# A gated cross-attention block on one core: the softmax maxima turned by VectorE and DMAs, and one stretch of 64-row products a pair

## The chip, the core and the metric

The kernel runs on one NeuronCore of one Trainium2 chip. The metric is the device time of one launch in microseconds (us). Three runs of the kernel before took 507.63, 507.86 and 507.89 us, so its median is 507.86 us. The engines are TensorE (PE in the profile, with its weight loads as PEld), VectorE (DVE), ScalarE (ACT), GpSimd (POOL) and SyncE (SP), which here only issues DMAs.

## The reference, cut to what matters

Eight sequences of 256 tokens with 128 features go through a cross-attention to a context of 256 tokens and 128 learned memory keys, and then through a mixture of eight experts. The change touches the attention:

```python
q = (layernorm(x) @ wq_w + wq_b)            # 16 heads of 64
k_ext = concat([ctx @ wk_w + wk_b, mk])     # 256 context keys and 128 memory keys
v_ext = concat([ctx @ wv_w + wv_b, mv])
scores = einsum('bhsd,bhtd->bhst', q, k) / sqrt(64)
attn = softmax(scores, axis=-1)
out = einsum('bhst,bhtd->bhsd', attn, v) @ wo_w + wo_b
x = x + tanh(g_xattn) * out                 # then layernorm, router, experts, residual
```

## The kernel before, in words

**Work units.** The 2048 tokens are cut into 4 blocks of 512 tokens (two sequences), and the 16 heads into 8 pairs of heads. That makes 32 units, numbered 0 to 31 and called pairs here; the attention handles one pair after the other. Behind the last pair come the experts: 56 chunks of 128 hidden features, each with a gate, an up and a down product.

**What one pair needs.** Each matrix is held as a rounded high part and the rest (low part), and a product is three products of parts. The steps, with the letters that the kernel's order tables use:

- Q, K (`project`, L546) and V (`values`, L559): projections, products over all 128 rows of the array. ScalarE takes the high part out of PSUM, VectorE the low part (L1029, L1034), and VectorE takes out V (L1047).
- M (`scores`, L574): scores with the queries as rows, four chunks of 128 queries, two heads side by side, each product over 64 rows of the array. They serve the maximum alone. VectorE reduces each chunk to the negative maximum (`maximum`, L1056) into `nmax`.
- N (`shifts`, L585): four products with the identity turn `nmax` from columns into rows; ScalarE copies the rows to `shift` (`shift_out`, L848).
- S (`scores_t`): scores with the keys as rows, three parts of 128 keys (part 0 the memory keys, L604; parts 1 and 2 the context's, L614), over 64 rows. Each part starts with two products of `top_row` and `shift` (L600) that subtract the maxima. ScalarE takes the exponential (`exps`, L862, letter E) into `probs`.
- A (`weigh`, L630 and L637): the probabilities times the values, two heads in two halves of the array's columns (128x64); ScalarE copies the result out of `bank_o` (L869, letter T on ScalarE).
- D on GpSimd (`add_keys`, L1331 and L1335): two additions that sum the three parts of the probabilities; P on TensorE (`sum_keys`, L651) sums them over the keys for two pairs at a time, and the first addition of an even pair waits for the P of the two pairs before. Then, for every four pairs, VectorE inverts the sums in eight pieces (R, L1067), SP spreads them over partitions by two DMAs a pair (`broadcast`, L452), and GpSimd normalises (C, L1341) and, after a ScalarE copy (H, L874), takes the low part (B, L1345).
- O (L663) projects four pairs back; Z, L and G belong to the residual, the second layer norm and the router of a block.

**Order.** Every engine runs its instructions in program order. The order is written out by hand: the tables `PE_TURN`, `ACT_TURN`, `DVE_TURN` and `POOL_TURN` give each kind of step a position in units of one period (one pair), `FIRST_*`, `LAST_*` and `LATE_*` override single steps, and `turns` (L137) sorts them. `F0` and `FT` place the experts' chunks on the same axis. SP's order is a plain loop over groups of four pairs (L473). In a steady period TensorE's order before is: S.0 S.1 M.0 M.1 (of the next pair), A.0 to A.2 (of the pair before), P in every second period, M.2 M.3, S.2, V, N, Q, then what the period has of O, Z, L, G or context and input turns, then K.

**PSUM.** Three double banks (`double[0]` to `double[2]`), `bank_o` and `bank_s`. `S_DOUBLE` and `M_DOUBLE` (L293) say which double bank a part of S or a chunk of M takes. A step waits for whoever empties the bank's last user (`left`, L328).

**Two bands of storage.** `probs` has two slots, one for even and one for odd pairs; `o_raw` has six.

## Time and profile before

| | us |
|---|---|
| median of three runs | 507.86 |
| the profiled execution | 509.5 |
| its span, first to last instruction | 507.6 |

| engine | busy us | share of the span |
|---|---|---|
| PE (matmuls) | 491.7 | 97% |
| PEld (weight loads) | 352.9 | 70% |
| POOL | 355.6 | 70% |
| DVE | 349.8 | 69% |
| ACT | 289.2 | 57% |

The mean granted clock of TensorE is 0.997 of full speed. In the rows further down, a timeline row has the start, the time until the end of the last instruction merged into it, the engine, the source line, the operation, what it writes and reads, shapes and a count. Matmuls are pipelined, so the end of one overlaps the start of the next: what a step costs TensorE is the distance between the starts of two rows, not the sum of durations.

### The profile page before, as it was taken

How to read it: one execution, taken by the hardware profiler on the slowest of the kernel's cores; microseconds unless marked ns; L12 is line 12 of the kernel's file. 1: busy time of each engine (PE TensorE's matmuls, PEld its weight loads, DVE VectorE, ACT ScalarE, POOL GpSimd, SP SyncE). 2: the span in 40 equal slices, each digit the busy share in tenths (PEclk: the TensorE clock that was granted, in tenths of full speed). 3: DMA queues.
4: the chain of work that ended last, by engine and by line, in shares of the span. 5: the costliest groups of instructions: out<-in, count | busy, mean ns of one | idle time of the engine just before them, and what ended most of it. 6: DMA issues, size and time to landing. Idle time of an engine off the chain costs nothing.

```text
span 507.6 us, 9325 instructions
## 1 busy us (share of the span) xinstructions
PE 491.7 (97%) x3463; PEld 352.9 (70%) x3467; DVE 349.8 (69%) x628; ACT 289.2 (57%) x429; POOL 355.6 (70%) x280
## 2 busy tenths in 40 slices
PE   7899999999999999999999999999999999998997
PEld 5666766667676666767666676767667777787885
DVE  3665668557566765766785577777989769668762
ACT  3454556554673655566465655655676674465553
POOL 3263657794498579749866993984999786865663
PEclk9899999999999999999999999999999999999999
DMA  8600000500320150041007303203700610000000
GB/s 289 174 0 2 2 1 9 77 0 1 52 34 2 13 71 1 1 58 28 1 3 133 93 1 47 37 3 49 113 1 1 77 29 0 1 21 1 1 23 21
DMA packets 19517, 18.66 MB, mean 37 GB/s; under 512 B 3224, under 2 KB 14608, under 8 KB 19472
## 3 DMA queue, kind: packets, MB, share of 16 engines
q1 hardware_dynamic: 18272, 15.95, 18.3%
q10 hardware_dynamic: 1200, 2.12, 1.3%
q8 instruction: 28, 0.46, 0.4%
q14 instruction: 17, 0.14, 0.1%
HBM read 8.62 MB, written 1.05 MB: 19 GB/s over the span
## 4 chain that ended last, share of the span: by engine, by line
PE 80%; DVE 7%; DMA 4%; issue 3%; ACT 3%; POOL 1%; SPq 0%; DVEq 0%; ACTq 0%; POOLq 0%
PE double L700 11%; PE bank_o L637 10%; PE double L546 8%; PE double L614 8%; PE double L574 7%; PE bank_o L630 6%; PE double L559 5%; PE bank_o L724 5%; PE double L600 5%; PE double L604 4%; PE bank_o L663 3%; PE bank_s L651 3%; DMA probs<-in_L_xattn_mk 2%; PE double L585 2%; DMA r_bc<-recip 2%
## 5 line engine op out<-in xcount | busy, mean ns | idle before, releaser
L1056 DVE TENSOR_REDUCE nmax<-double 128x2 fp32r<-128x768 f32 x128 | 116.5, 952 | 60.4 <-PE double L574 60.4
L862 ACT ACTIVATE probs<-double 128x1024 f32<-128x1024 f32 x96 | 95.9, 1025 | 41.8 <-PE double L614 31.9
L1331 POOL TENSOR_TENSOR psum_keys<-probs 128x1024 f32<-128x1024 f32 x32 | 76.3, 2385 | 34.1 <-PE bank_s L651 17.3
L1335 POOL TENSOR_TENSOR psum_keys<-psum_keys,probs 128x1024 f32<-128x1024 f32 x32 | 76.8, 2401 | 21.3 <-ACT probs L862 18.2
L1380 POOL TENSOR_TENSOR qk<-ffn_work,qk 128x512 fp32r<-128x512 f32 x42 | 54.5, 1301 | 25.2 <-ACT qk L937 25.0
L1341 POOL TENSOR_TENSOR o_raw<-o_raw,r_bc 128x512 f32<-128x512 f32 x32 | 41.8, 1315 | 34.5 <-DMA r_bc<-recip 34.4
L637 PE MATMUL bank_o<-probs,v_sb 128*64 128x256 f32 x512 | 60.9, 379 | 0.0
L637 PEld LDWEIGHTS bank_o<-probs,v_sb 128*64 128x64 f32 x512 | 36.7, 137 | 32.1 <-issue 14.0
L869 ACT ACTIVATE o_raw<-bank_o 128x512 f32<-128x512 f32 x32 | 19.1, 598 | 69.1 <-PE bank_o L637 66.6
L614 PEld LDWEIGHTS double<-qk 64*128 64x128 f32 x768 | 54.6, 185 | 4.2
L614 PE MATMUL double<-qk 64*128 64x256 f32 x768 | 56.0, 277 | 0.0
L700 PE MATMUL double<-xT,wqk 128*128 128x512 f32 x192 | 54.1, 398 | 0.5 <-DVE v_sb L1187 0.3
L929 ACT ACTIVATE ffn_work<-double 128x512 f32<-128x512 f32 x56 | 33.2, 594 | 31.0 <-PE double L700 30.7
L574 PE MATMUL double<-qk 64*128 64x384 f32 x256 | 42.3, 389 | 5.1 <-DVE qk L1034 2.8
L1029 DVE SCALAR_TENSOR_TENSOR qk<-double,bq,qk 128x512 fp32r<-128x512 f32 x32 | 24.0, 751 | 33.7 <-ACT qk L838 33.7
L724 PE MATMUL bank_o<-qk,wvs 128*128 128x512 f32 x112 | 43.8, 397 | 0.0
L574 PEld LDWEIGHTS double<-qk 64*128 64x128 f32 x256 | 21.0, 184 | 31.4 <-issue 25.5
L600 PE MATMUL double<-shift,top_row 64*128 64x512 f32 x192 | 41.5, 428 | 1.0 <-issue 0.7
L700 PEld LDWEIGHTS double<-xT,wqk 128*128 128x128 f32 x192 | 35.6, 188 | 9.4 <-DVE v_sb L1187 1.2
L1345 POOL TENSOR_TENSOR oT<-o_raw,oT 128x512 fp32r<-128x512 f32 x32 | 41.4, 1306 | 0.0
L700 PE MATMUL double<-xT,cT 128*128 128x512 f32 x144 | 41.0, 393 | 0.0
L1187 DVE TENSOR_TENSOR ffn_work<-double,ffn_work 128x512 f32<-128x512 f32 x42 | 28.7, 686 | 17.2 <-PE double L700 11.7
(174 smaller groups left out, 895.3 us busy)
## 6 DMA issues: line engine op xcount, KB each, us to landing
r_bc<-recip SPq DMA_DIRECT2D x64, 128.0 KB, 3.8
x_tok<-in_x SPq DMA_DIRECT2D x4, 256.0 KB, 5.4
ffn_work<-in_ctx SPq DMA_DIRECT2D x4, 256.0 KB, 8.4
out<-ffn_work SPq DMA_DIRECT2D x3, 256.0 KB, 2.3
ffn_work<-in_L_ffn_w_gate SPq DMA_DIRECT2D x1, 704.0 KB, 6.0
ffn_work<-in_L_ffn_w_up SPq DMA_DIRECT2D x1, 704.0 KB, 6.6
bv_room<-in_L_ffn_w_down SPq DMA_DIRECT2D x8, 88.0 KB, 3.6
probs<-in_L_xattn_wq_w ACTq DMA_DIRECT2D x1, 512.0 KB, 4.0
```

Of the source, the lines that this page charges most:

```text
L574: ins = nc.tensor.matmul(bank[:, hh, 0:T], q_of(gp, 0)[rows, c * P:(c + 1) * P], k_high(gp)[rows, at:at + T], start=True, stop=True)
L600: nc.tensor.matmul(bank[:, hh, :], top_row[heads[hh], :], shift[heads[hh], gp % 2, :], start=True, stop=False)
L614: ins = nc.tensor.matmul(bank[:, hh, cols], keys[rows, :], q_of(gp, qs)[rows, cols], start=False, stop=(bb == BB - 1 and k == 2))
L637: ins = nc.tensor.matmul(bank_o[hh * DK:(hh + 1) * DK, cols], v_sb[:, g % 2, 2 * bb + j - 1, at:at + DK], probs[:, slot, j, hh, cols], sta ...
L700: ins = nc.tensor.matmul(bank, gate_up(w, ws, chunk(n)), xT[:, xs, block(n // NJ)], start=(k == 0), stop=(k == 2))
L724: ins = nc.tensor.matmul(bank_d[:, :], wd_parts[wpart][:, chunk(n), :], hid_parts[:, n % RING, hs, :], start=(n % NJ == 0 and k == 0), sto ...
L862: nc.scalar.activation(probs[:, gp % PSLOT, j, :, :], double_of("S", n)[:, :, :], ACT.Exp).then_inc(att["exped"], 1)
L1056: nc.vector.tensor_reduce(nmax[:, gp % 2, c:c + DK + 1:DK], double_of("M", n)[:, :, 0:T], axis=AX.X, op=ALU.max, negate=True).then_inc(att ...
L1331: nc.gpsimd.tensor_tensor(total, at[:, 0], at[:, 1], ALU.add).then_inc(att["summed1"], 1)
L1335: nc.gpsimd.tensor_tensor(total, total, at[:, 2], ALU.add).then_inc(att["summed"], 1)
L1341: nc.gpsimd.tensor_tensor(o, o, r_bc[:, gp % RSLOT, :], ALU.mult).then_inc(att["normed"], 1)
L1380: nc.gpsimd.tensor_tensor(hid_parts[:, n % RING, 1, :], hid[n % RING], hid_parts[:, n % RING, 0, :].bitcast(F32), ALU.subtract).then_inc(f ...
```

## The change

1. N goes: `shifts` and `shift_out` are removed, with their four products on TensorE and their copy on ScalarE. In their place VectorE runs `turn_maxima` (letter T in its table) behind the last maximum: a copy of `nmax` to bfloat16, a subtraction that gives the rest as a second bfloat16 part, and a transposition in blocks of 32x32. SP then writes the rows to `shift` by four DMAs (`rows_in`), one for each block of 32 partitions, each of 16 rows of 64 bytes. `shift` and `top_row` become bfloat16, and the two parts stand on separate partitions that the same 64-row product sums.
2. TensorE's order in a steady period becomes S.0 M.0 S.1 M.1 S.2 M.2 M.3 (P) A.0 A.1 A.2 K (O, Z, L, G or a turn) Q V. A now belongs to the same pair as S.
3. In S.0 the six products with the memory keys come first and the two products that subtract the maxima last; the wait for the DMAs stands between them.
4. `probs` has one slot; `spare` takes what lay in the second slot during loading. The exponentials of a pair wait for A and for GpSimd's additions of the pair before. `o_raw` has eight slots, two of them in `spare`.
5. `S_DOUBLE`, `M_DOUBLE` and the single banks are dealt out anew; V takes `bank_o`. The experts' gate and up banks become the halves of the double banks.
6. SP follows a table of its own, in which the rows of the maxima, the broadcasts and the late weight loads are sorted.
7. At the end, the first gate and up products of the experts (fG0, fU0) come ahead of the last S, and wait for three of the four weight pieces only. The copy of the layer norm's output leaves `ln2_high` for a step of its own (J), behind the low part's wait. Positions of most steps in the tables are shifted.

The diff, cut to its core:

```diff
-PSLOT = 2
-OSLOT = 6
+OSLOT = 8
-FT = 0.224
-F0 = PAIRS + 0.2
+FT = 0.222
+F0 = PAIRS - 0.82
-           "Q": [(1, -1.26)], "K": [(1, -1.08)], "V": [(1, -1.32)],
-           "M": [(1, -0.82), (1, -0.8), (1, -0.45), (1, -0.43)], "N": [(1, -0.27)],
-           "S": [(1, 0.0), (1, 0.09), (1, 0.59)], "A": [(1, 1.22), (1, 1.3), (1, 1.38)],
+           "K": [(1, -1.34)], "Q": [(1, -1.27)], "V": [(1, -1.13)],
+           "M": [(1, -1.0), (1, -0.8), (1, -0.69), (1, -0.67)],
+           "S": [(1, 0.02), (1, 0.11), (1, 0.22)], "A": [(1, 0.36), (1, 0.45), (1, 0.54)],
...
-            "M": [(1, -0.8), (1, -0.7), (1, -0.44), (1, -0.34)],
-            "R": [(4, 4.93), (4, 4.98), (4, 5.03), (4, 5.15), (4, 5.4), (4, 5.45), (4, 5.5), (4, 5.93)], "Y": [(8, 12.98)],
+            "M": [(1, -0.95), (1, -0.76), (1, -0.64), (1, -0.55)], "T": [(1, -0.45)],
+            "R": [(4, 4.6), (4, 4.62), (4, 4.64), (4, 4.81), (4, 4.82), (4, 5.6), (4, 5.62), (4, 5.64)], "Y": [(8, 12.8)],
...
-             "W": [(1, -1.45)], "D": [(1, 0.57), (1, 0.8)], "C": [(4, 6.36), (4, 6.46), (4, 7.3), (4, 7.43)],
-             "B": [(4, 7.06), (4, 7.19), (4, 8.06), (4, 8.19)], "R": [(8, 16.1)], "U": [(8, 16.2), (8, 16.2), (8, 16.2), (8, 16.2)]}
+             "W": [(1, -1.69)], "D": [(1, 0.34), (1, 0.57)], "C": [(4, 6.2), (4, 6.33), (4, 6.92), (4, 7.05)],
+             "B": [(4, 7.18), (4, 7.31), (4, 7.82), (4, 7.95)], "R": [(8, 15.9)], "U": [(8, 16.0), (8, 16.0), (8, 16.0), (8, 16.0)]}
+
+SP_TURN = {"N": [(1, -0.44)], "B": [(4, 5.82), (4, 5.83), (4, 6.35), (4, 6.48)]}
...
+SHORT = range(2, PAIRS)
+LAST_PE = {**{("M", CH * n): n - 0.95 for n in SHORT}, ("Z", NBLK - 2): PAIRS - 1.36, **{("A", 3 * PAIRS - 3 + j): PAIRS - 0.7 + 0.02 * j for j in range(3)}}
...
+LAST_DVE = {**{("V", n): n - 1.04 for n in SHORT}, ("X", NBLK - 2): PAIRS - 1.3, ("N", NBLK - 2): PAIRS - 1.1, ("G", NBLK - 2): PAIRS - 1.03}
...
-        probs = sb("probs", [P, PSLOT, 3, 2, BLK])
+        probs = sb("probs", [P, 3, 2, BLK])
+        spare = sb("spare", [P, 2 * HD + D + 2 * P])
...
-        shift = sb("shift", [P, 2, BLK], F32R)
-        nmax = sb("nmax", [P, 2, DK + CH], F32R)
-        o_raw = sb("o_raw", [P, OSLOT, BLK])
+        shift = sb("shift", [P, 2, BLK], BF16)
+        nmax = sb("nmax", [P, 2 * CH])
+        nmax_2 = sb("nmax_2", [P, PART], BF16)
+        nmax_t = sb("nmax_t", [P, PART], BF16)
+        o_raw = sb("o_raw", [P, OSLOT - 2, BLK])
...
-        S_DOUBLE, M_DOUBLE = (0, 1, 0), (2, 0, 2, 1)
-        SINGLE = {"c": 0, "x": 1, "V": 0, "Q": 1, "K": 0, "b": 1, ("V", 0): 1, ("V", 2): 1}
+        S_DOUBLE, M_DOUBLE = (0, 2, 0), (1, 1, 2, 1)
+        SINGLE = {"c": 3, "x": 3, "Z": 3, "L": 3, "G": 3, "O": 3, "V": 6, "Q": 5, "K": 4, "b": 5, ("V", 0): 4, ("V", 1): 5, ("c", 0): 4, ("x", 0): 5}
...
-            if kind == "M" and n % CH < CH - 1: after(eng, att["maxed"], n)
-            if kind == "M" and n % CH == CH - 1: after(eng, att["shifted"], n // CH)
+            if kind == "M": after(eng, att["maxed"], n)
...
+                def rows_in(gp):
+                    after(sp, att["turned"], gp)
+                    after(sp, att["scored_t"], 3 * (gp - 2) + 2)
+                    for b in range(P // PART):
+                        row = shift[0:1, gp % 2, b * PART:(b + 1) * PART]
+                        dst = bass.AP(row.tensor, row.offset, [[PART * row.ap[0][0], 4], [P, CH], [1, PART]])
+                        sp.dma_start(dst, nmax_t[b * PART:b * PART + 4 * CH, :]).then_inc(row_in[gp % 2], 16)
...
+                for t, n in turns(SP_TURN, {}, {}, {}, last=[(20.7, "gu", 0), (PAIRS - 1.65, "wd", 0), (PAIRS - 0.9, "sel", 0)]):
+                    if t == "N": rows_in(n)
+                    if t == "B":
+                        after(sp, att["recip_done"], RECIPS * (n // GRP) + RECIPS - 1)
+                        broadcast(n)
...
-                def shifts(gp):
-                    bank = double_of("M", CH * gp + CH - 1)[:, 0, :]
-                    after(pe, att["maxed"], CH * gp + CH - 1)
...
                 def scores_t(n):
...
                     if j == 0:
-                        after(pe, att["shifted"], gp)
                         after(pe, att["q_lo"], gp)
                         after(pe, att["k_lo"], gp)
...
                     if j == 0:
                         for k, (ks, qs) in enumerate(((0, 0), (0, 1), (1, 0))):
                             for hh, rows in enumerate(heads):
+                                nc.tensor.matmul(bank[:, hh, :], mem_k[rows, p, ks, :], q_of(gp, qs)[rows, :],
+                                                 start=(k == 0), stop=False)
+                        after(pe, row_in[gp % 2], gp // 2, 16 * P // PART)
+                        ins = less_maxima(False, True)
                     else:
+                        less_maxima(True, False)
...
                 def up(w, n):
                     if n == 0:
-                        after(pe, att["exped"], 3 * PAIRS - 1)
-                        after(pe, att["maxed"], CH * PAIRS - 1)
+                        after(pe, att["exped"], 3 * PAIRS - 4)
+                        pe.wait_ge(mid["gu_lo"], len(SPLIT) - 1)
...
                 def exps(n):
                     if j == 0:
-                        after(act, att["weighed"], gp - PSLOT)
-                        after(act, att["summed"], gp - PSLOT)
+                        after(act, att["weighed"], gp - 1)
+                        after(act, att["summed1"], gp - 1)
+                    if j == 2:
+                        after(act, att["summed"], gp - 1)
...
+                def turn_maxima(gp):
+                    whole = nmax[:, :].rearrange("p (h c) -> p h c", h=2)
+                    part = nmax_2[:, 0:4 * CH].rearrange("p (h k c) -> p h k c", h=2, k=2)
+                    after(dve, att["maxed"], CH * gp + CH - 1)
+                    after(dve, att["turned"], gp - 1)
+                    nc.vector.tensor_copy(part[:, :, 0, :], whole).then_inc(att["parted0"], 1)
+                    after(dve, att["parted0"], gp)
+                    nc.vector.tensor_tensor(part[:, :, 1, :], whole, part[:, :, 0, :], ALU.subtract).then_inc(att["parted1"], 1)
+                    after(dve, att["parted1"], gp)
+                    after(dve, row_in[(gp - 1) % 2], (gp - 1) // 2, 16 * P // PART)
+                    nc.vector.transpose(nmax_t[:, :], nmax_2[:, :]).then_inc(att["turned"], 1)
```

## Rows read from the trace of the kernel before

**Rows 1.** The page: busy time and share of each engine
```profile
PE 491.7 (97%) x3463; PEld 352.9 (70%) x3467; DVE 349.8 (69%) x628; ACT 289.2 (57%) x429; POOL 355.6 (70%) x280
```

**Rows 2.** Busy time by stage: stage, its us, each engine's busy us (count), clock
```profile
33.27:106.30 73.03, 71.80 (x599) 49.21 (x598) 46.87 (x68) 41.32 (x55) 43.34 (x32) 1.00 0.11 16
106.30:365.10 258.80, 256.27 (x2071) 175.67 (x2070) 179.36 (x320) 148.30 (x205) 194.45 (x143) 1.00 0.24 36
365.10:370.83 5.73, 5.73 (x59) 3.95 (x57) 5.66 (x4) 4.79 (x5) 5.73 (x4) 1.00 0.03 4
```

**Rows 3.** The same view, pairs 16 to 23 one by one: pair 23, the sum
```profile
275.49:285.09 9.60, 9.60 (x82) 6.82 (x81) 6.88 (x12) 6.20 (x9) 9.46 (x8) 1.00 0.74 200
sum 90.23, PE 89.14 PEld 61.67 DVE 61.47 ACT 51.33 POOL 68.99; mean PE 11.14 PEld 7.71 DVE 7.68 ACT 6.42 POOL 8.62
```

**Rows 4.** Timeline of TensorE in the period of pair 19
```profile
230.34 0.50 PE L600 MATMUL double<-shift,top_row 64*128 64x512 f32 x2
230.68 0.86 PE L604 MATMUL double<-qk,mem_k 64*128 64x512 f32 x6
231.37 0.40 PE L600 MATMUL double<-shift,top_row 64*128 64x512 f32 x2
231.61 0.88 PE L614 MATMUL double<-qk 64*128 64x256 f32 x12
232.32 0.77 PE L574 MATMUL double<-qk 64*128 64x384 f32 x4
233.02 1.08 PE L630 MATMUL bank_o<-probs,mem_v 128*64 128x512 f32 x4
...
235.76 0.62 PE L574 MATMUL double<-qk 64*128 64x384 f32 x4
236.22 0.40 PE L600 MATMUL double<-shift,top_row 64*128 64x512 f32 x2
...
237.26 0.98 PE L559 MATMUL double<-wvs,cT 128*128 128x256 f32 x6
238.12 0.46 PE L585 MATMUL double<-ident_r,nmax 128*65 128x128 f32 x4
238.42 0.91 PE L546 MATMUL double<-xT,wqk 128*128 128x512 f32 x3
```

**Rows 5.** Timeline of VectorE in the same period: the second two maxima
```profile
236.24 1.82 DVE L1056 TENSOR_REDUCE nmax<-double 128x2 fp32r<-128x768 f32 x2 [0.78 <-PE double L574]
```

**Rows 6.** Timeline of ScalarE in the same period: the first exponential
```profile
231.57 1.02 ACT L862 ACTIVATE probs<-double 128x1024 f32<-128x1024 f32 x1 [0.44 <-PE double L604]
```

**Rows 7.** Groups by line on GpSimd: busy us, mean ns | idle before, releasers
```profile
L1335 POOL TENSOR_TENSOR psum_keys<-psum_keys,probs 128x1024 f32<-128x1024 f32 x32 | 76.8, 2401 | 21.3 <-ACT probs L862 18.2
L1331 POOL TENSOR_TENSOR psum_keys<-probs 128x1024 f32<-128x1024 f32 x32 | 76.3, 2385 | 34.1 <-PE bank_s L651 17.3 <-ACT probs L862 16.8
...
L1345 POOL TENSOR_TENSOR oT<-o_raw,oT 128x512 fp32r<-128x512 f32 x32 | 41.4, 1306 | 0.0
```

**Rows 8.** Timeline of VectorE, then GpSimd, at the end of the attention
```profile
368.15 1.21 DVE L1212 TENSOR_TENSOR probs<-comb,v_sb 128x32 f32<-128x32 f32 x1
369.39 2.29 DVE L1214 CAST v_sb<-probs 128x32 bf16<-128x32 f32 x1
371.71 0.19 DVE L1216 TENSOR_TENSOR probs<-probs,v_sb 128x32 f32<-128x32 f32 x1
371.94 2.28 DVE L1218 CAST v_sb<-probs 128x32 bf16<-128x32 f32 x1
...
369.27 2.36 POOL L1331 TENSOR_TENSOR psum_keys<-probs 128x1024 f32<-128x1024 f32 x1
371.78 2.40 POOL L1335 TENSOR_TENSOR psum_keys<-psum_keys,probs 128x1024 f32<-128x1024 f32 x1
```

**Rows 9.** DMA issues on SP: L462, ns min/median/max; page, part 6, us to landing
```profile
L462 SPq DMA_DIRECT2D bv_room<-in_L_ffn_w_down x8: 334/436/576, 355.1 to 358.5; - x8
...
r_bc<-recip SPq DMA_DIRECT2D x64, 128.0 KB, 3.8
...
out<-ffn_work SPq DMA_DIRECT2D x2, 128.0 KB, 1.9
```

More of the change, by code:

```diff
@@ L258, in k_low, with o_of @@
             return qk[:, gp % 2, 2 * BLK + KW:]
+        def o_of(gp):
+            slot = gp % OSLOT
+            return o_raw[:, slot, :] if slot < OSLOT - 2 else spare[:, (slot - OSLOT + 2) * BLK:(slot - OSLOT + 3) * BLK]
         def block(blk):
@@ L313, in banks_of @@
                 return (6 + n,)
-            if kind in "QKV" or (kind, n) in FIRST:
-                return (4 + SINGLE.get((kind, n), SINGLE[kind]),)
+            if kind in SINGLE and (kind, n) not in TAIL:
+                return (SINGLE.get((kind, n), SINGLE[kind]),)
             if (kind, n) in TAIL:
                 return (7,)
-            return (6,) if kind != "A" or n % 3 == 0 else ()
+            return (6,) if n % 3 == 0 else ()
         on_bank = [[t for t in pe_turn if t[0] in "QKVMSAcwbxOZLG" and k in banks_of(*t)] for k in range(8)]
         def single_of(kind, n):
-            return (single + [bank_o, bank_s])[banks_of(kind, n)[0] - 4]
+            return (half_double + [bank_o, bank_s])[banks_of(kind, n)[0]]
         def double_of(kind, n):
@@ L576, in scores @@
                     ins.then_inc(att["scored"], 1)
-                def shifts(gp):
-                    bank = double_of("M", CH * gp + CH - 1)[:, 0, :]
-                    after(pe, att["maxed"], CH * gp + CH - 1)
-                    if gp == 0:
-                        pe.wait_ge(loads["rows_set"], 2)
-                    for c in range(CH):
-                        ins = nc.tensor.matmul(bank[0:DK + 1, c * P:(c + 1) * P], nmax[:, gp % 2, c:c + DK + 1], ident_r[:, :],
-                                               start=True, stop=True)
-                    ins.then_inc(att["shift_tr"], 1)
                 def scores_t(n):
@@ L598, in scores_t, with less_maxima @@
                     heads = [slice(hh * DK, (hh + 1) * DK) for hh in range(2)]
-                    for hh in range(2):
-                        nc.tensor.matmul(bank[:, hh, :], top_row[heads[hh], :], shift[heads[hh], gp % 2, :], start=True, stop=False)
+                    def less_maxima(start, stop):
+                        for hh in range(2):
+                            ins = nc.tensor.matmul(bank[:, hh, :], top_row[heads[hh], :], shift[heads[hh], gp % 2, :], start=start, stop=stop)
+                        return ins
                     if j == 0:
@@ L630, in weigh @@
                             ins = nc.tensor.matmul(bank_o[hh * DK:(hh + 1) * DK, :], mem_v[:, h * DK:(h + 1) * DK],
-                                                   probs[:, slot, 0, hh, :], start=True, stop=False)
+                                                   probs[:, 0, hh, :], start=True, stop=False)
                     else:
@@ L638, in weigh @@
                                                        v_sb[:, g % 2, 2 * bb + j - 1, at:at + DK],
-                                                       probs[:, slot, j, hh, cols], start=False, stop=(j == 2 and bb == BB - 1))
+                                                       probs[:, j, hh, cols], start=False, stop=(j == 2 and bb == BB - 1))
                     if j == 2:
@@ L868, in out_raw @@
                         act.wait_ge(loads["identb_done"], 1)
-                    nc.scalar.activation(o_raw[:, gp % OSLOT, :], bank_o[:, :], ACT.Copy).then_inc(att["o_out"], 1)
+                    if gp == OSLOT - 2:
+                        act.wait_ge(loads["mk_tr"], 2)
+                    nc.scalar.activation(o_of(gp), bank_o[:, :], ACT.Copy).then_inc(att["o_out"], 1)
                 def out_high(gp):
@@ L972, in _ @@
                 dve.wait_ge(loads["cleared"], 8)
-                for hh in range(2):
-                    nc.vector.memset(top_row[hh * DK:hh * DK + 1, :].bitcast(F32), 1.0).then_inc(loads["rows_set"], 1)
+                for i in range(4):
+                    nc.vector.memset(top_row[i * PART:i * PART + 1, :], 1.0).then_inc(loads["rows_set"], 1)
                 def ln1_stats(b):
```

170 lines of the change are left out of this document (79 added, 91 removed), and 6 rows, old and new, of tables (DVE_TURN, PE_TURN).

## The prediction

> **What bounds the kernel now.** I read the busy shares first, then the stages, then eight pairs one by one, then the timelines of one pair. TensorE is busy for 97% of the span, no other engine above 70% [rows 1]. By stages, pairs 1 to 7 take 73.03 us, pairs 8 to 30 take 258.80, pair 31 alone 5.73; in the first two TensorE is busy 98 to 99% of the time at full clock [rows 2]. So the attention is bound by what TensorE executes in order, and a step taken from it is worth its place between two starts. The plainest period takes 9.60, the mean of eight 11.28 (90.23 / 8); periods with P are 1.0 longer, with O another 2.8 [rows 3]. GpSimd has 68.99 us of work in these 90.23. The reader should also see in the timeline that TensorE changes its shape four times a period: 64 rows (S, M), 128x64 (A), 64 rows again, 128 rows, back [rows 4].
>
> **What leaves TensorE.** N costs 0.30 (238.12 to 238.42). A pair of L600 takes 0.34 as the first after a change of shape and 0.24 otherwise; the twelve L614 take 0.71 [rows 4]. Leaving the 64-row shape for V costs about 0.25 (six products of 256 columns take 0.86 where twelve 64-row ones, two at a time, take 0.71, and S.2's twelve lose 0.10 at their end), entering it from A about 0.10 (M.2 and M.3 take 0.46, not 0.36). After the change these two are gone and one from A to K is new; no row has it, so I bound it by those two, 0.10 to 0.25, and take 0.20, as it ends in the 128-row shape like the dearer one. Net -0.15. M.0 and M.1 take 0.70 before A, of which 0.19 is the change to A's shape, which stays, and 0.15 the wait for the first exponential, which goes. Sum: -0.60.
>
> **What comes in on TensorE.** M.0 and M.1 now share a double bank, and M.3 too. A maximum starts 0.48 behind its products and two take 1.82 [rows 5], so M.1 can start 1.45 after M.0 where S.1 (0.95) would let it at 1.13: +0.32. M.3 waits for the second maximum by the same reckoning: +0.17. The products with maxima in bfloat16 keep their 512 columns; I take 0.24 as before. Net of all this, TensorE needs 9.5 in the plainest period, 0.1 less than now, and some 0.3 less on the mean, as periods with P lose small waits too.
>
> **The path of the maxima.** This sets the period in my forecast. I count from the start of M.0. The fourth maximum ends at 4.9 (M.1 1.45, M.2 2.6, M.3 2.95; third maximum 3.1, fourth 4.0) [rows 4, 5]. Then VectorE copies, subtracts and transposes. The first two have SBUF operands only, and the rows at the end of the attention show such operations: 0.19 when GpSimd is idle (371.71), but 2.29 and 2.28 while GpSimd's additions run; each ends with the addition (369.27 + 2.36 = 371.63; 371.78 + 2.40 = 374.18) [rows 8]. The changed kernel puts the turn there: S.0 ends at 0, the first exponential starts 0.20 later and takes 1.02 [rows 6], the second ends at 2.4, so GpSimd adds from 2.45 to 4.84 and again to 7.22 [rows 7]. Copy and subtraction are through at 7.6, the transposition (nearest row 0.19) at 7.8. SP issues four DMAs: eight issues of L462 start over 3.4 us, 0.49 apart; the shortest landing on the page is 1.9 from its issue, the usual one of L452 3.8, of 128 KB each [rows 9]. For 1 KB I take the shortest: 7.8 + 3 x 0.49 + 1.9 = 11.2. The two products behind the wait take 0.24, and the next M.0 starts at **11.4**. SP's queue holds nothing else then: the broadcasts that wait for GpSimd stand behind rows that are older.
>
> The transposition might be held by GpSimd too. By the Trainium skill (SBUF — State Buffer, section "Who interferes with whom"), a VectorE operation with at most one SBUF input, outside the two-port modes, does not contend with GpSimd. No row here has one; if it were held like a copy, a quarter of the periods, where another operation follows the additions, would be longer by up to 1.3.
>
> Over four pairs the additions start at different times. Pair 0 of four: P runs first, from 3.3 to 4.4, so the additions end at 9.3, and the next M.0 comes at 13.4 (TensorE needs 13.3 there with O, 10.5 without). Pair 1: 11.4. Pair 2: GpSimd normalises until about 5, the copy slips in ahead of the first addition, the subtraction behind it at 7.4: 11.4. Pair 3: GpSimd has four operations of 1.31 [rows 7] and a copy left over, the additions end near 8.7; 11.4 to 12.7 by where the copy slips in, I take 12.0. Sum 48.2.
>
> **Sum.** Pairs 8 to 30 are five times four and three: 5 x 48.2 + 13.4 + 11.4 + 11.4 = 277.2 against 258.80: **+18.4**. Pairs 1 to 7 (2 and 4 like the first of four): 11.4 + 13.4 + 11.4 + 13.4 + 11.4 + 11.4 + 12.0 = 84.4 against 73.03: **+11.4**. Pair 0: the first maxima meet an idle GpSimd and are covered by V moved ahead; the rows of pair 1 are not: **+3**, between 0 and 5. The end: fG0 and fU0, six products that would take 1.4 later, and N, now run or vanish in a wait ahead of S.31: **-2**. Together +30.8 on an execution of 509.5 us (span 507.6 and 1.9 around it); the median lies 1.6 below that, so I set it on 507.9: **538.7**.
>
> **What costs nothing, and by which cover.** ScalarE loses N's copy; it is at 57% [rows 1]. The single slot of probs makes the next exponential wait for additions that end at 9.3 at the latest; it comes at 11.6. VectorE's K, Q and V halves, and the inversions, queue behind the turn; their readers come a period later, and the last, V, is out by about 10. In a period of 9.5 that cover is gone, and M.1 would wait another 0.3 or more. SP's reordered weight loads, the eight slots of o_raw and ScalarE's separate layer-norm copy change no reader's time that I can find.
>
> **Rivals.** *Hidden rows (faster).* The turn slips through between GpSimd's operations, or SP's DMAs land sooner: fourth maximum 4.9, three operations 0.7, DMAs 3.4, products 0.24: 9.2, under TensorE's 9.5. Then the mean gain of 0.3 holds, or 0.6 if the maxima's waits are small: 31 pairs x 0.35 + 2 = 13, so **495**, 488 to 502. For it: TensorE is the bound and the removed work is real. Against it: both SBUF operations arrive at 4.95, with an addition under way in every kind of period. The Trainium skill (TensorEngine Tiling, section "Key Properties") says that a change of tiling mode drains the engine; by that rule alone the change gains. The rows agree on a price, 0.10 to 0.25 each, but it is too small against the path.
>
> *Half hidden (near nothing).* The copy and subtraction of even pairs get in before P lets the additions start (4.95 against 4.5, a margin of 0.45), and the rows land in 1.4: odd pairs 10.9, even ones at TensorE's need. Eight pairs: 4 x 10.9 + 10.9 + 11.3 + 2 x 13.3 = 92.4, against 90.23: 31 x 0.27 = +8, +3 at the start, -2: **517**, and down to 505 if pair 3 of four escapes too. *Slower still:* rows landing in 3.0 add 1.1 to most periods, +25: **564**.
>
> **How the numbers follow.** Forecast (path of the maxima, held by GpSimd) 0.55, its own range 520 to 556; half hidden 0.11 (0.05 slower, 0.04 the same, 0.02 faster); hidden 0.29 (0.01 of it the same); slower still 0.05. The range must reach the faster case to leave out no more than 2 in 10: 492 to 556. About 0.2% (1 us) is what a measurement of this kernel can tell from no change: faster 0.28 + 0.02 = 0.30, same 0.05, slower 0.55 + 0.05 + 0.05 = 0.65.
>
> **What would show it.** In the profile after: copies and subtractions of `turn_maxima` at 1 to 2.4 us on the mean instead of 0.2, ending with GpSimd's additions; TensorE idle for 1 to 2.5 us ahead of the second L600 row of S.0, released by a DMA into shift, in three of four pairs; its busy share near 91%; M.1 idle about 0.3 on VectorE; no idle ahead of A. The forecast is wrong if the turn's operations take 0.2, if the four DMAs land within 2.5 of the transposition, or if GpSimd's additions start later than the turn. The step that I trust least is the landing of the DMAs, the one that decides most is whether the additions hold the turn.

## The result, and the profile after

The changed kernel takes 560.16 us (median of four runs, 556.54 to 562.52) where the kernel before, run beside it, takes 507.88: 1.101 times as long, with a 95% interval of 1.094 to 1.109. The forecast was slower, 538.7 within 492 to 556; the sign came, the time lies above the range. A ratio, here and below, leaves out executions more than 1.5% above the fastest of their kernel, so it can differ from the quotient of the medians.

The profiled execution took 562.5, its span is 560.7, 53.1 more than before. First the page's busy line, against [rows 1]:

```profile
PE 497.7 (89%) x3339; PEld 342.7 (61%) x3339; DVE 410.6 (73%) x726; ACT 274.9 (49%) x397; POOL 355.2 (63%) x280
```

TensorE is no longer the bound: 89% instead of 97%. It also has 124 instructions fewer and is busy 6 us longer, which no removal explains; the clock does, further down. VectorE has 61 us more. Next the stages, cut at the first product of S.0 of pairs 0, 1, 8 and 31 (stage, its us, busy us and count of TensorE, its weight loads, VectorE, ScalarE and GpSimd, granted clock, DMA share, GB/s):

```profile
26.86:35.60 8.74, 8.72 (x76) 6.00 (x75) 7.54 (x10) 4.96 (x7) 6.38 (x5) 1.00 0.01 2
35.60:118.54 82.94, 72.65 (x565) 47.85 (x564) 59.73 (x89) 38.44 (x49) 46.86 (x33) 0.96 0.10 14
118.54:404.45 285.91, 256.06 (x1964) 169.51 (x1963) 227.37 (x381) 136.98 (x180) 186.38 (x138) 0.98 0.19 29
404.45:560.70 156.25, 139.13 (x651) 108.22 (x650) 101.51 (x215) 83.75 (x143) 105.87 (x84) 0.96 0.13 21
```

Against [rows 2]: up to pair 1 +2.3 (35.60 against 33.27), pairs 1 to 7 +9.9, pairs 8 to 30 +27.1, from pair 31 to the end +13.8 (before, 507.6 - 365.10 = 142.5). The forecast had +3, +11.4, +18.4 and -2. So the start and the first seven pairs came nearly as reckoned, the latter in part by luck: their granted clock of 0.96 is some 3 us that the forecast did not have. 9 are missing in pairs 8 to 30 and 16 at the end.

What TensorE waits for (engine, line, releaser: us in all, times, longest):

```profile
PEld double L612 <- DMA shift<-nmax_t: 48.5, 25, 8.3
PE double L612 <- DMA shift<-nmax_t: 37.7, 23, 7.9
```

L612 are the products that subtract the maxima. The rows reach `shift` too late 23 times, and one of these waits takes 7.9. The turn of the maxima by operation, on VectorE (busy us, mean ns):

```profile
L1088 DVE CAST nmax<-nmax 128x8 bf16<-128x8 f32 x32 | 27.6, 864 | 1.1
L1090 DVE TENSOR_TENSOR nmax<-nmax 128x8 bf16<-128x8 f32 x32 | 27.6, 861 | 1.1
L1094 DVE STREAM_TRANSPOSE nmax_t<-nmax 128x32 bf16<-128x32 bf16 x32 | 6.8, 211 | 1.1
```

Copy and subtraction take 0.17 where they are free; in 22 of the 32 turns one of them takes 1.6 to 2.4 (in the turn of pair 28 the other takes 1.2 as well). Such an operation is called held below: it ends when an operation of GpSimd ends. The transposition takes 0.21 every time, also in the ten turns where it lies inside an addition. One such turn, that of pair 10, on VectorE, GpSimd, SP and TensorE (start, us until the end of the last one merged):

```profile
137.75 0.17 DVE L1088 CAST nmax<-nmax 128x8 bf16<-128x8 f32 x1
137.96 2.28 DVE L1090 TENSOR_TENSOR nmax<-nmax 128x8 bf16<-128x8 f32 x1
140.28 0.21 DVE L1094 STREAM_TRANSPOSE nmax_t<-nmax 128x32 bf16<-128x32 bf16 x1
...
137.84 2.38 POOL L1368 TENSOR_TENSOR psum_keys<-psum_keys,probs 128x1024 f32<-128x1024 f32 x1
...
140.51 2.22 SPq L473 DMA_DIRECT2D shift<-nmax_t  x4
...
141.19 0.98 PE L618 MATMUL double<-qk,mem_k 64*128 64x512 f32 x6
143.82 0.39 PE L612 MATMUL double<-shift,top_row 64*128 64x512 bf16 x2 [1.65 <-DMA shift<-nmax_t]
```

The copy slips in 0.09 before GpSimd's second addition, the subtraction does not, and ends with it (140.24 against 140.22). From the end of the transposition (140.49) to the products 3.33 us pass. From M.0 (132.71) the transposition ends at 7.8 and the next M.0 (144.03) starts at 11.3: this is the path of the forecast, which had 7.8 and 11.4.

Two other places are not. Pair 11, SP alone (the turn of that pair was free and ended at 149.61):

```profile
142.84 9.09 SPq L463 DMA_DIRECT2D r_bc<-recip  x8
152.02 2.97 SPq L473 DMA_DIRECT2D shift<-nmax_t  x4
```

The rows start 2.4 after their transposition, because the third and fourth pair of broadcasts stand ahead of them on SP and wait for GpSimd's normalisation. The same holds in pairs 7, 15, 19 and 23. And pair 31, on VectorE, SP and TensorE:

```profile
400.74 0.21 DVE L1094 STREAM_TRANSPOSE nmax_t<-nmax 128x32 bf16<-128x32 bf16 x1
...
394.15 7.09 SPq L463 DMA_DIRECT2D r_bc<-recip  x6
401.29 0.58 SPq L478 DMA_DIRECT2D bv_room<-in_L_ffn_sw_down  x1
401.92 1.32 SPq L481 DMA_DIRECT2D bv_room<-in_L_ffn_sw_down  x1
403.28 4.41 SPq L483 DMA_DIRECT2D bv_room<-in_L_ffn_w_down  x8
407.78 1.20 SPq L463 DMA_DIRECT2D r_bc<-recip  x2
409.08 3.13 SPq L473 DMA_DIRECT2D shift<-nmax_t  x4
...
404.45 0.96 PE L618 MATMUL double<-qk,mem_k 64*128 64x512 f32 x6
413.30 1.03 PE L612 MATMUL double<-shift,top_row 64*128 64x512 bf16 x4 [7.88 <-DMA shift<-nmax_t]
```

Ten DMAs for the down weights and two of a broadcast are issued ahead of the rows of pair 31, which stand ready from 400.95 on. The down weights themselves come late, because six DMAs of broadcasts stand ahead of them until 401.24.

Last, pairs 20 and 21: the timeline of VectorE, then of TensorE, and in a second fence the stage of pair 21 (columns as in the stages above):

```profile
271.01 2.16 DVE L1178 CAST route_work<-route_work 128x8 f32<-128x8 uint32 x1
...
277.35 0.68 DVE L1111 TENSOR_TENSOR x2ln<-double,y_half 128x512 f32<-128x512 f32 x1
...
278.83 0.65 DVE L1052 SCALAR_TENSOR_TENSOR qk<-double,bq,qk 128x512 fp32r<-128x512 f32 x1
...
278.18 0.44 PE L596 MATMUL double<-qk 64*128 64x384 f32 x2 [1.13 <-DVE x2ln L1111]
279.62 0.39 PE L612 MATMUL double<-shift,top_row 64*128 64x512 bf16 x2 [1.00 <-DVE qk L1052]
...
281.57 1.84 PE L634 MATMUL double<-qk 64*128 64x256 f32 x12
```

```profile
275.85:289.27 13.42, 11.29 (x82) 7.96 (x82) 11.47 (x23) 5.51 (x8) 9.40 (x9) 0.87 0.39 117
```

Here the rows came in time, and TensorE waits all the same, twice, for VectorE: its router steps (one held for 2.16, like the turn) and the inversions have made O's second half and Q's low part late. Behind these waits the granted clock is 0.87 of full speed on the mean of the period (0.50, that is 1.2 GHz and not 2.4, from 280.1 to 283.4), and the twelve products of S.2 take 1.84 where they take 1.07 at full clock.

### The profile page after: what moved, and what is told of

Read it like the earlier page. It is cut to its first block, busy times and chain, and to the rows that moved or that the text cites. A ratio compares the mean times of both kernels' runs of the same rounds, so it can differ in the third digit from the quotient of the medians.

```text
span 560.7 us, 9378 instructions
## 1 busy us (share of the span) xinstructions
PE 497.7 (89%) x3339; PEld 342.7 (61%) x3339; DVE 410.6 (73%) x726; ACT 274.9 (49%) x397; POOL 355.2 (63%) x280
## 4 chain that ended last, share of the span: by engine, by line
PE 37%; DVE 28%; SPq 11%; DMA 9%; issue 8%; POOL 4%; ACT 2%; DVEq 0%; POOLq 0%; ACTq 0%
PE double L724 9%; DVE nmax L1079 8%; SPq L473 7%; PE double L634 5%; PE bank_o L748 5%; DMA r_bc<-recip 5%; DVE nmax L1090 5%; DMA shift<-nmax_t 4%; PE double L596 4%; DVE nmax L1088 4%; SPq L463 3%; PE double L612 3%; PE double L568 2%; PE double L683 2%; PE bank_o L657 2%
## 5 line engine op out<-in xcount | busy, mean ns | idle before, releaser
L1079 DVE TENSOR_REDUCE nmax<-double 128x2 f32<-128x768 f32 x128 | 119.6, 956 | 51.7 <-PE double L596 51.5
L879 ACT ACTIVATE probs<-double 128x1024 f32<-128x1024 f32 x96 | 98.3, 1025 | 109.6 <-PE double L612 75.3
L1364 POOL TENSOR_TENSOR psum_keys<-probs 128x1024 f32<-128x1024 f32 x32 | 76.8, 2400 | 75.4 <-ACT probs L879 38.3
L634 PE MATMUL double<-qk 64*128 64x256 f32 x768 | 76.7, 335 | 0.0
L612 PE MATMUL double<-shift,top_row 64*128 64x512 bf16 x192 | 40.6, 415 | 40.7 <-DMA shift<-nmax_t 37.7
L1374 POOL TENSOR_TENSOR o_raw<-o_raw,r_bc 128x512 f32<-128x512 f32 x24 | 30.5, 1277 | 54.5 <-DMA r_bc<-recip 54.5
L634 PEld LDWEIGHTS double<-qk 64*128 64x128 f32 x768 | 63.9, 211 | 1.7 <-issue 0.2
L596 PE MATMUL double<-qk 64*128 64x384 f32 x256 | 52.2, 421 | 8.8 <-DVE route_work L1158 1.8
L612 PEld LDWEIGHTS double<-shift,top_row 64*128 64x128 bf16 x192 | 10.6, 97 | 60.4 <-DMA shift<-nmax_t 48.5
L596 PEld LDWEIGHTS double<-qk 64*128 64x128 f32 x256 | 26.0, 198 | 24.0 <-DVE nmax L1079 13.7
L888 ACT ACTIVATE o_raw<-bank_o 128x512 f32<-128x512 f32 x24 | 14.4, 599 | 53.4 <-PE bank_o L657 53.4
L1057 DVE SCALAR_TENSOR_TENSOR qk<-double,bk,qk 128x512 fp32r<-128x512 f32 x32 | 22.8, 713 | 22.9 <-ACT qk L865 22.6
```

Source lines behind the costliest of these rows:

```text
L596: ins = nc.tensor.matmul(bank[:, hh, 0:T], q_of(gp, 0)[rows, c * P:(c + 1) * P], k_high(gp)[rows, at:at + T], start=True, stop=True)
L612: ins = nc.tensor.matmul(bank[:, hh, :], top_row[heads[hh], :], shift[heads[hh], gp % 2, :], start=start, stop=stop)
L634: ins = nc.tensor.matmul(bank[:, hh, cols], keys[rows, :], q_of(gp, qs)[rows, cols], start=False, stop=(bb == BB - 1 and k == 2))
L879: nc.scalar.activation(probs[:, j, :, :], double_of("S", n)[:, :, :], ACT.Exp).then_inc(att["exped"], 1)
L1079: nc.vector.tensor_reduce(nmax[:, c:c + CH + 1:CH], double_of("M", n)[:, :, 0:T], axis=AX.X, op=ALU.max, negate=True).then_inc(att["maxed" ...
L1364: nc.gpsimd.tensor_tensor(total, probs[:, 0], probs[:, 1], ALU.add).then_inc(att["summed1"], 1)
```

## The experiments

All times are medians beside runs of the kernel before on the same chip; that took 509.37 in the first group of four, 508.05 in the second, then 508.39 and 507.65.

**One cause at a time.** Three edits of the changed kernel, and all three together.

The load of the down weights behind the rows of pair 31:

```diff
-last=[..., (PAIRS - 1.65, "wd", 0), ...]
+last=[..., (PAIRS - 1.42, "wd", 0), ...]
```

> SP's load of the down weights (11 DMAs, one of which waits for the last V) moved from ahead of the rows of pair 31 to behind them. Theory (SP's queue): the 7.9 us that the first product with maxima of pair 31 waits in the changed kernel come from these DMAs standing ahead of its rows; the wait falls under 0.5, the time falls by about 8, to 552. Rival (the experts need the weights anyway): the experts' first down product, or ScalarE's high part ahead of it, waits for the load that now comes some 3 us later, and half or more of the 8 is given back: 556 to 560.

Measured: 558.89 (ratio 1.093, 1.087 to 1.100), no difference that can be told from the changed kernel. The theory misses; the time lies where the rival had it, but not for the rival's reason, the down weights. The wait of pair 31 does fall, from 7.9 to 1.9, but 4.1 of these 6.0 are given back inside the last A. ScalarE, then TensorE, in that run:

```profile
416.40 0.31 ACT L945 ACTIVATE v_sb<-y_half 128x128 bf16<-128x128 f32 x1 [5.90 <-DMA y_half<-in_selector]
416.62 1.00 ACT L879 ACTIVATE probs<-double 128x1024 f32<-128x1024 f32 x1
...
417.68 1.97 PE L657 MATMUL bank_o<-probs,v_sb 128*64 128x256 f32 x8 [4.07 <-ACT probs L879]
```

ScalarE's copy of the experts' selector stands ahead of the third exponential of pair 31, because the change starts the experts' axis a period earlier (`F0`), and on SP the selector stands at the end of the table (-0.9), behind the down weights. One wait had covered another.

The third and fourth broadcast of a group behind the rows of the pair that follows:

```diff
-"B": [(4, 5.82), (4, 5.83), (4, 6.35), (4, 6.48)]
+"B": [(4, 5.82), (4, 5.83), (4, 6.57), (4, 6.58)]
```

> SP's third and fourth broadcast of every four pairs moved behind the rows of the pair after (6.35 and 6.48 to 6.57 and 6.58). Theory (SP's queue): in pairs 7, 11, 15, 19 and 23 the turn is not held (copy and subtraction 0.17 each) and yet TensorE waits 1.5 to 2.4 ahead of the maxima's products, because the rows stand behind broadcasts that wait for GpSimd's normalisation; these waits fall to 0.3 or less, which gives 2.2 + 1.8 + 1.7 + 1.3 + 1.7 = 8.7: 551. Rival (the broadcasts are needed as early as they were): the normalisation of two pairs comes 2 us later, O waits for the last low part, and the time stays at 558 to 562.

Measured: 548.99, from runs that lie far apart (543.28 to 555.04); ratio 1.068, 1.060 to 1.075. That is 11 less by the medians and 17 by the ratios, where the theory had 8.7. It holds against the rival: in the trace (of the slowest of the four, 555.04) TensorE waits nowhere ahead of O. The waits for the rows, in that run:

```profile
PE double L612 <- DMA shift<-nmax_t: 23.5, 18, 2.0
```

They are 14.2 less than the 37.7 of the changed kernel. The waits of pairs 7, 15, 19 and 23 are gone, that of pair 11 is nearly halved, and that of pair 31 is 1.8 instead of 7.9, which the theory did not have: its down weights stand behind two DMAs of a broadcast fewer, and their first issue is 8.3 ahead of S.31, where it was 3.2. Of this, 2.6 are given back inside the last A, as in the run before.

The turn by reductions, which have one SBUF operand:

```diff
-nc.vector.tensor_copy(part[:, :, 0, :], whole)
-nc.vector.tensor_tensor(part[:, :, 1, :], whole, part[:, :, 0, :], ALU.subtract)
+nc.vector.tensor_reduce(part[:, :, 0, :], both[:, :, :, 0:1], axis=AX.X, op=ALU.max)
+nc.vector.tensor_reduce(both[:, :, :, 1], part[:, :, 0, :].unsqueeze(3), axis=AX.X, op=ALU.max, negate=True)
+nc.vector.tensor_reduce(part[:, :, 1, :], both, axis=AX.X, op=ALU.add)
```

> The turn's copy and subtraction replaced by three reductions with one SBUF operand each (a maximum over one element that rounds, one that negates, a sum over two elements). Theory (held by GpSimd): each takes about 0.2 beside GpSimd's additions as well, the turn is through 0.8 after the fourth maximum instead of 2.6, and the waits of the pairs that were held (1, 2, 4, 6, 10, 12, 14, 16, 18, 20, 22, 24, 26, 28, 30) nearly go: about 24 us, 536; the SP-bound waits of pairs 7, 11, 15, 19, 23 and 31 stay. Rival (the landing): the rows still need 3.3 from the transposition, so that only part of each wait goes: 546 to 550. Second rival: reductions are held like copies: 560.

Measured: 525.34 (1.031, 1.025 to 1.036), 35 less and not 24. The waits for the rows, in that run:

```profile
PE double L612 <- DMA shift<-nmax_t: 13.5, 7, 8.1
```

The second rival falls, and so does the first: from the transposition 3.3 us or more still pass, but a turn that ends 2 us sooner hides them. The waits are 24.2 less, as the theory had it. The surplus of 11 is TensorE's own time: it is busy 486.2 for the products that took 497.7, at a granted clock of 0.987 instead of 0.969 on the mean of the span.

All three:

> The three edits together. Theory: the gains add, 8 + 8.7 + 24 = 41, and VectorE, no longer late by held operations, and the clock, which fell in stretches behind long waits, give back up to 9 more in pairs 20 to 29: 510 to 519. Rival (VectorE is the next bound): the maxima of M.0 and M.1 are waited for instead, 0.5 to 1 a pair: 525 to 535.

Measured: 519.13 (1.016, 1.010 to 1.022), just above the theory's 510 to 519 and 6 below the reductions alone: the waits on SP of pairs 7 to 23 are gone, but the wait of pair 31 is only moved, as in the first run (7.6 inside the last A). The row that decides between reductions and copies stands in this run: VectorE in pair 20, and GpSimd's addition beside it.

```profile
244.79 2.38 POOL L1368 TENSOR_TENSOR psum_keys<-probs 128x1024 f32<-128x1024 f32 x1
...
244.91 0.16 DVE L1088 TENSOR_REDUCE nmax<-nmax 128x8 bf16<-128x8 f32 x1
245.11 0.16 DVE L1090 TENSOR_REDUCE nmax<-nmax 128x8 f32<-128x8 bf16 x1
245.30 0.17 DVE L1094 TENSOR_REDUCE nmax<-nmax 128x8 bf16<-128x16 f32 x1
245.51 0.21 DVE L1098 STREAM_TRANSPOSE nmax_t<-nmax 128x32 bf16<-128x32 bf16 x1
245.64 1.55 DVE L1182 CAST route_work<-route_work 128x8 f32<-128x8 uint32 x1
```

During one addition three reductions and a transposition pass freely, and the cast that comes next, of eight numbers in each partition, waits until the addition ends at 247.17.

**Who holds.** The changed kernel with one wait more, on the other side:

```diff
 after(pool, att["exped"], 3 * gp + 1)
+if gp + 1 < PAIRS:
+    after(pool, att["parted1"], gp + 1)
```

> The changed kernel with one wait more: GpSimd's first addition of a pair waits for the subtraction of the next pair's turn; nothing else is touched. Theory (the holder is GpSimd's addition, not the operations themselves): copy and subtraction take 0.17 each in nearly all pairs, though they are the same instructions as in the changed kernel; the waits of the held pairs go as with the reductions, GpSimd's additions end some 3 us later, which its idle time covers in most pairs: 525 to 535 (the SP-bound waits and the 8 us of pair 31 stay). Rival (GpSimd has no 3 us to give): P, O or the next first exponential waits for additions that end at 10 instead of 7.2, and the time stays over 545.

Measured: 528.27 (1.037, 1.033 to 1.041). The theory holds. The same copy and subtraction, by group (the last row is GpSimd's first addition, with what ended its idle time):

```profile
L1088 DVE CAST nmax<-nmax 128x8 bf16<-128x8 f32 x32 | 9.3, 292 | 1.1
L1090 DVE TENSOR_TENSOR nmax<-nmax 128x8 bf16<-128x8 f32 x32 | 7.6, 237 | 1.1
...
L1366 POOL TENSOR_TENSOR psum_keys<-probs 128x1024 f32<-128x1024 f32 x32 | 78.4, 2449 | 77.1 <-issue 47.8 <-DVE nmax L1090 27.6 <-ACT probs L879 1.7
```

864 and 861 ns became 292 and 237 though nothing in VectorE's program changed, and GpSimd could afford to wait: it is idle 77.1 us ahead of this addition, where it was 75.4 without the edit. Waiting on purpose for 0.4 us of VectorE costs less than being run into.

**What S.0's new order is worth.** The changed kernel with the maxima's products first again:

```diff
+after(pe, row_in[gp % 2], gp // 2, 16 * P // PART)
+less_maxima(True, False)
 for k, (ks, qs) in enumerate(((0, 0), (0, 1), (1, 0))):
...
-after(pe, row_in[gp % 2], gp // 2, 16 * P // PART)
-ins = less_maxima(False, True)
```

> The changed kernel with one part undone: in S.0 the two products that subtract the maxima stand first again, with their wait, and the six products by memory keys behind them. Theory (TensorE waits for the rows in 24 of the 31 later pairs): the six products, 0.70 a pair, no longer lie in the wait but behind it: 24 x 0.70 = 17 more, 573 to 579. Rival (what sets the period is GpSimd's addition, which follows the exponential and is late already, or VectorE): the pairs are longer by less, 560 to 567.

Measured: 572.94 (1.123, 1.117 to 1.128), 13 more by the medians, just under the theory's 573 to 579 and above the rival: the six products had lain inside TensorE's wait for the rows, and with the old order they follow it. This part of the change is a gain where rows come late.

**The end.** The three edits, SP's selector load ahead of the down weights, ScalarE's copy of it behind the last exponential:

```diff
-last=[..., (PAIRS - 0.9, "sel", 0)]
+last=[..., (PAIRS - 1.43, "sel", 0)]
...
-[(F0 + 0.1, "sel", 0)]
+[(PAIRS - 0.545, "sel", 0)]
```

> The three edits of before (later load, rows first, reductions), and SP's selector load put ahead of the down weights, ScalarE's copy of the selector behind the last exponential instead of ahead of it. Theory (the end): with the rows of pair 31 in time, the 7.9 us went over into the last A, which waits for the third exponential of pair 31, because ScalarE's copy of the selector, which the new start of the experts puts ahead of that exponential, waits for a DMA at the end of SP's queue; without it the time falls by 7 to 8 from 519: 511 to 512. Rival (the down weights): the experts' first down product then waits for weights that are loaded 12 us later than before, and the gain is 0 to 4: 515 to 519.

Measured: 513.94 (1.012, 1.009 to 1.014): 5 less by the medians and 2 by the ratios, where 7 to 8 were reckoned. The wait inside the last A is gone; 2.4 ahead of the last P, for GpSimd's last addition, stand in its place, and 1.2 ahead of the second gate product, for ScalarE.

**VectorE's held router steps.**

```diff
-"H": [..., (8, 20.58), (8, 20.59)]
+"H": [..., (8, 20.77), (8, 20.78)]
```

> As the run with the selector moved, and VectorE's last two router steps (the uint32 cast and the products with the index, two SBUF operands each, held by GpSimd's additions in pairs 20 and 28) put behind K's low part. Theory (VectorE late behind held router steps): M.0 and S.1 of pairs 21 and 29 wait less, 1.5 to 2.5 and 0.5 to 1.5 us: 3 below the run without this edit, 508 to 509. Rival (only moved): the held operations stand ahead of another reader, Y or the low part of Q, and nothing is gained: within 1 of that run.

Measured: 508.55 (1.001, 0.999 to 1.004), 5.4 less than without the edit, where 3 were reckoned. Pair 21 takes 9.77 instead of 12.91 from S.0 to S.0, pair 29 9.81 instead of 11.24.

**The turn against N, in the same order.** N on TensorE and its copy on ScalarE put back, once beside the run with the selector moved, once beside the last kernel of this study.

```diff
+def shifts(gp):
+    ...
+    for c in range(CH):
+        ins = nc.tensor.matmul(bank[0:DK + 1, c * P:(c + 1) * P], nmax[:, gp % 2, c:c + DK + 1], ident_r[:, :], start=True, stop=True)
...
-if t == "T": turn_maxima(n)
-if t == "N": rows_in(n)
```

> The changed order with one stretch of 64-row products, SP's and the selector's edits kept, but the maxima turned by TensorE and copied by ScalarE as in the kernel before (N behind A, shift and top_row in float32r, no turn on VectorE, no rows on SP). Theory (N is worth its 0.30 on TensorE and nothing else): TensorE needs 0.3 a pair more than with the turn unheld, 31 x 0.3 = 9 more than the run with the selector moved, 520, and 10 above the kernel before less what the one stretch gives. Rival (the stretch is worth more than the turn): VectorE has 0.9 us a pair less to do and is no longer late in pairs 20, 21, 29 and 30, which gives back 5 or more: 509 to 515. If it lies at 505 or under, the turn is worth nothing, and the whole gain is the new order's.

Measured: 520.16 (1.022, 1.020 to 1.025), 6.2 above its neighbour, where the theory had 9. Pairs 21 and 29, where VectorE is late, take 2.1 less than in that neighbour (11.91 and 10.17, against 12.91 and 11.24).

> The same kernel as the one beside it (split load and all edits), but with the maxima turned by TensorE and ScalarE as in the kernel before. Theory: the turn off TensorE is worth 0.30 a pair where nothing waits for it, less what VectorE's 0.9 us a pair cost: 6 (as between the two earlier runs that differ in this alone) to 9 above its neighbour, 509 to 512, so slower than the kernel before, and the one stretch of 64-row products is worth nothing by itself. Rival (the mended tables alone made the gain): within 2 of its neighbour.

Measured: 518.43 (1.022, 1.019 to 1.024), 13 above its neighbour, more than the 6 to 9 of the theory. The timeline of TensorE in this run, and the stage from S.0 of pair 0 to S.0 of pair 31, the attention:

```profile
139.77 0.45 PE L597 MATMUL double<-ident_r,nmax 128*65 128x128 f32 x4
140.06 0.91 PE L559 MATMUL double<-cT,wqk 128*128 128x512 f32 x3
```

```profile
27.17:370.61 343.44, 336.55 (x2727) 231.20 (x2725) 236.38 (x389) 195.75 (x265) 243.68 (x176) 1.00 0.20 30
```

N costs 0.29, as before; 31 of them are 9.0 of the 12 by which this attention is longer than with the turn (below). The other 3 are busy time as well (336.55 against 324.46), not waits; which products they are was not followed. It is also 2.5 longer than that of the kernel before: the new order, with its one stretch of 64-row products, gains nothing by itself.

**A version that beats both.** All edits, and three more in the tables: GpSimd's last two additions ahead of the normalisation of pairs 26 and 27, the first SiLU right behind the last exponential, VectorE's third weight piece behind V.

```diff
-LAST_POOL = {}
+LAST_POOL = {("D", 2 * PAIRS - 2): PAIRS - 1.1, ("D", 2 * PAIRS - 1): PAIRS - 1.09}
-("fL", 0): 1.25, ("H", PAIRS - 6): 0.9, ("H", PAIRS - 5): 1.9,
+("fL", 0): 0.8, ("H", PAIRS - 6): 2.45, ("H", PAIRS - 5): 2.9,
-enumerate((9.4, 5.4, 2.44, 1.4))
+enumerate((9.4, 5.4, 2.03, 1.4))
```

> All edits so far, and three in the tables at the end: GpSimd's additions of pair 31 ahead of the normalisation of pairs 26 and 27; ScalarE's first SiLU (and its table load) right behind the last exponential, its two copies for pairs 26 and 27 later; VectorE's third weight piece behind V instead of behind the turn (its two operations, two SBUF operands each, were held for 2.7 us ahead of K's and Q's low parts). Theory: TensorE's 2.5 us ahead of the last P, 1.2 ahead of the second gate product and most of the 1.5 ahead of S.1 of pair 30 go: 4 to 5 below the 508.5 of the run before, 503.5 to 504.5, so below the kernel before. Rival (other waits stand behind): the experts' first down product waits for the weights that land at 373.7 whatever TensorE does ahead, and at most 2 is gained: 506 to 508.

Measured: 505.92 (0.9947, 0.9926 to 0.9969): 0.5% faster than the kernel before, less than the theory's 503.5 to 504.5. The three stages of that run, then of the kernel before, cut at S.0 of pairs 0 and 31:

```profile
0.00:27.14 27.14, 21.32 (x89) 11.06 (x91) 14.68 (x36) 10.79 (x20) 9.85 (x22) 0.94 0.71 216
27.14:358.97 331.83, 324.46 (x2603) 213.99 (x2601) 252.21 (x510) 181.09 (x234) 241.02 (x176) 1.00 0.18 28
358.97:504.70 145.73, 136.38 (x651) 105.89 (x650) 99.06 (x214) 83.32 (x143) 104.86 (x84) 1.00 0.15 26
sum 504.70, PE 482.16 PEld 330.94 DVE 365.95 ACT 275.20 POOL 355.73; mean PE 160.72 PEld 110.31 DVE 121.98 ACT 91.73 POOL 118.58
```

```profile
0.00:24.46 24.46, 19.30 (x78) 14.17 (x80) 12.36 (x28) 10.37 (x20) 8.38 (x21) 0.93 0.80 239
24.46:365.42 340.96, 336.33 (x2738) 231.38 (x2736) 232.41 (x396) 195.16 (x267) 245.61 (x178) 1.00 0.20 31
365.42:507.60 142.18, 136.07 (x652) 107.34 (x652) 105.04 (x206) 83.63 (x144) 101.62 (x82) 1.00 0.09 16
```

The attention is 9.1 shorter, 0.29 a pair; 2.7 go to the start and 3.6 to the experts. Of the last, ScalarE's 3.5 us wait for the down weights was the suspect:

```diff
-(PAIRS - 1.42, "wd", 0), (PAIRS - 1.43, "sel", 0)
+(PAIRS - 1.65, "wd", 0), (PAIRS - 1.438, "we", 0), (PAIRS - 1.437, "sel", 0)
-enumerate((9.4, 5.4, 2.03, 1.4))
+enumerate((9.4, 5.4, 2.3, 1.4))
```

> As the run before, with the load of the down weights cut in two (seven DMAs ahead of the rows of pair 31, three behind them, all ahead of the last two broadcasts), and VectorE's third weight piece put between the inversions and K's low part. Theory (the end hangs on SP's order): ScalarE waited 3.5 for these weights at 367.4, and with it the gate products of the experts' first chunks (0.7 and 1.7 of idle TensorE); the wait goes or shrinks under 1, M.1 of pair 30 waits 1 less: 2.5 to 3.5 below 505.9, 502.5 to 503.5. Rival (the rows of pair 31 are late again): seven DMAs of 0.5 stand ahead of them, S.31 waits 1 to 3, and the sum is 504 to 507.

Measured: 505.25 (0.9949, 0.9918 to 0.9981), the same as without. ScalarE no longer waits, and TensorE stands still 2.1 a little later, ahead of a down product that waits for GpSimd's low part. What holds the experts' start after that was not followed.

## Why the prediction was wrong

**Right: what TensorE gains.** "0.1 less than now" in the plainest period and "some 0.3 less on the mean". With the rows in time the attention takes 331.83 instead of 340.96, 0.29 a pair; the plainest period gained more than forecast (9.33 in pair 9 of the changed kernel, against 9.60).

**Right: the path of the maxima and who holds it.** "Copy and subtraction are through at 7.6 [...] 11.2" rested on SBUF operands held by GpSimd's additions. They are held in 22 of 32 turns, and the experiments with reductions and with the later addition show it from both sides. From the transposition to the products 3.33 us were measured where 3.4 were reckoned: the four issues took 0.56 each and not 0.49, the last one landed in 1.6 and not 1.9. The Trainium skill (SBUF — State Buffer, section "Who interferes with whom") says that casts in a two-port mode contend with GpSimd, that operations with two SBUF operands contend with a GpSimd instruction that reads SBUF, and that reductions never do on this chip; the traces agree, with 2.28 for a subtraction, 1.55 for a cast and 0.16 for the reductions during additions. The transposition, which the forecast left open, was never held.

**Right on the sum, by luck: the four kinds of period.** From M.0 to M.0, pairs 8 to 19 take 13.04, 11.32, 12.47 and 10.99 on the mean of the four kinds, together 47.8; the forecast had 13.4, 11.4, 11.4 and 12.0, together 48.2. The third was wrong by a clause: "SP's queue holds nothing else then: the broadcasts that wait for GpSimd stand behind rows that are older." They stand ahead of the rows of every fourth pair, which start 2.4 to 2.6 late, while the turn of these pairs, which the forecast had held, is free. The fourth was too dear: the copy is held to the end of the first addition (1.6 to 1.8), but the subtraction slips in ahead of the second. The two misses, 1.1 up and 1.0 down, cancel.

**Wrong: the cover of VectorE's other work.** "VectorE's K, Q and V halves, and the inversions, queue behind the turn; their readers come a period later." In plain periods they do. In the periods that also hold router steps or pieces of the experts' weights the cover is gone: from M.0 to M.0, pairs 20 to 29 took 132.1 where the forecast's kinds give 48.2 + 48.2 + 13.4 + 11.4 = 121.2. The row of pair 21 shows it, and moving two router steps alone gave 5.4 back. This is 11 of the 22 us by which the forecast fell short, the clock that fell behind these waits included (pairs 21, 26, 27 and 28 have 0.87 to 0.90).

**Wrong: the end.** "SP's reordered weight loads [...] change no reader's time that I can find", and -2. It is +13.8: 7.9 are the rows of pair 31 behind the down weights on SP, some 3 are products at the lower clock (139.13 busy, against 136.39 before), and what the other 3 are was not followed. Behind the wait for the rows lay another, for the selector, which the first experiment uncovered. The order table of SP had all of it: the load at -1.65, the rows at -1.44. This is 16 of the 22; pairs 1 to 7, the start and pairs 8 to 19 gave some 4 back.

**Not priced at all: the clock.** Behind its waits TensorE ran at half clock for stretches. Its busy time, 497.7, is 15.5 above the 482.16 that the same products take in the faster version with a clock of 0.997 on the mean. The clock lost by the two spans, 560.7 x 0.031 - 504.7 x 0.003 = 15.9, is as much. So of the 56.0 us between the two spans some 15.5 are products at half clock, and a share of what is put down to the two steps above is this: the forecast charged a wait at its length, and it cost more.

**The rivals.** "Hidden rows", 495 (488 to 502), describes what the change does when held operations and SP's order are mended: 505.92, with 9.1 of the 11 us that the rival had for the attention (31 x 0.35); the start and the end do not follow it. "Half hidden" had part of the mechanism: in seven of the twelve periods with P from pair 8 on, both operations do get in. But in five of these seven the rows then stand on SP behind broadcasts or down weights, and in four others (8, 12, 20, 28) the first addition starts 0.3 to 0.6 ahead of the copy, so its time of 517 fails. "Slower still", by landings of 3.0, falls with landings of 1.6.

## What to carry to other kernels

A small step that is taken off the bound engine and put in a chain over three queues is worth its gain only if each queue lets it through: look for what stands ahead of it in program order there, wait and DMAs included, in every kind of period and at the end, where loads and first uses are packed together. An operation of eight numbers in each partition can cost 2.3 us if it needs what a neighbour holds; choose its form by what it shares, not by its size, or let the neighbour wait. And when a wait is removed and the time does not move, look for the next wait on the same stretch before dropping the theory.

## What the runs showed of the hardware that was not expected

A reduction over one element is a copy that GpSimd does not hold up: 0.16 to 0.17 in the row above, where the cast waits. SP's time for one issue does not follow the size: in the changed kernel (ns, min/median/max)

```profile
L473 SPq DMA_DIRECT2D shift<-nmax_t x128: 520/521/1386, 23.6 to 411.7; - x128
```

a DMA of 1 KB, 16 rows of 64 bytes, takes 0.52, and one of 88 KB 0.44 [rows 9]. And waits of 1.1 and 1.0 us close together, far shorter than the 7.9 of pair 31, were followed by products at half clock (1.84 for twelve that take 1.07 at full clock).
